# A selective-scan and feed-forward block: small statistics moved between GpSimd, VectorE and ScalarE, and the schedule laid anew

**Profile.** How to read it: one execution, slowest core, us unless ns; L and a number is a source line. 1 busy time by engine, 2 the same in 40 slices (tenths; PEclk the granted TensorE clock), 3 DMA queues, 4 the chain that set the end, 5 groups by cost and what they waited for, 6 DMA issues and landing times.

```text
span 2261.2 us, 35267 instructions
## 1 busy us (share of the span) xinstructions
PE 1999.3 (88%) x12514; PEld 1666.2 (74%) x12514; DVE 1902.4 (84%) x3365; ACT 1705.6 (75%) x3262; POOL 1914.8 (85%) x1332
## 2 busy tenths in 40 slices
PE   4586989999898998989899898989989898998887
PEld 2466687787877778787777878777777777777776
DVE  4778889798988979898897989889898997989871
ACT  4375787878878787886878788687877868788566
POOL 0689899898989989899998989989898998989960
PEclk8798999999999999999999999999999999999999
DMA  2304022040401304040130403013040310404000
GB/s 82 141 1 150 1 79 82 1 160 1 142 19 65 96 1 160 1 139 23 46 115 1 160 1 136 24 45 116 1 151 10 123 38 14 147 1 141 19 1 19
DMA packets 76160, 150.05 MB, mean 66 GB/s; under 512 B 16208, under 2 KB 42320, under 8 KB 75728
## 3 DMA queue, kind: packets, MB, share of 16 engines
q1 hardware_dynamic: 75984, 147.81, 19.7%
HBM read 138.34 MB, written 9.44 MB: 65 GB/s over the span
## 4 chain that ended last, share of the span: by engine, by line
DVE 34%; PE 28%; ACT 27%; issue 6%; POOL 4%; SPq 0%; DMA 0%; DVEq 0%; ACTq 0%; POOLq 0%
DVE ring L1255 18%; DVE psum_da L1255 5%; PE psum_f L498 5%; PE psum_f L632 5%; ACT psum_da L922 4%; PE psum_da L601 4%; PE psum_y L617 3%; PE psum_f L516 2%; ACT wide L1071 2%; PE psum_f L661 2%; ACT dt L1006 2%; DVE ring L1263 2%; POOL ring L1614 2%; ACT bcb L931 2%; ACT L1071 1%
## 5 line engine op out<-in xcount | busy, mean ns | idle before, releaser
L1621 POOL TENSOR_TENSOR ring<-ring,bcb 128x1024 f32<-128x1024 f32 x368 | 868.7, 2366 | 155.9 <-DVE state L1267 155.8
L1614 POOL TENSOR_TENSOR ring<-ws_sb,bcb 128x1024 f32<-128x1024 f32 x384 | 907.1, 2372 | 8.4 <-DMA bcb<-rows 8.4
L922 ACT ACTIVATE psum_da<-dt,a_sb 128x512 f32<-128x512 f32 x768 | 510.3, 686 | 210.1 <-DVE ring L1255 156.7
L1255 DVE TENSOR_TENSOR_SCAN ring<-psum_da,state,ring 128x512 f32<-128x512 f32 x476 | 583.8, 1268 | 58.5 <-ACT psum_da L922 57.5
L617 PE MATMUL psum_y<-ident,ring 128*128 128x128 f32 x4096 | 519.8, 275 | 19.1 <-POOL ring L1621 19.1
L617 PEld LDWEIGHTS psum_y<-ident,ring 128*128 128x128 f32 x4096 | 470.3, 142 | 85.5 <-issue 42.2
L661 PE MATMUL psum_f<-h_t,w_sb 128*128 128x256 f32 x1000 | 239.9, 386 | 31.0 <-ACT yg L960 21.4
L1255 DVE TENSOR_TENSOR_SCAN psum_da<-psum_da,state,ring 128x512 f32<-128x512 f32 x196 | 251.9, 1285 | 9.5 <-ACT psum_da L922 9.0
L1255 DVE TENSOR_TENSOR_SCAN ring<-ring,state,psum_da 128x512 f32<-128x512 f32 x168 | 205.3, 1264 | 62.7 <-ACT ring L922 55.9
L661 PEld LDWEIGHTS psum_f<-h_t,w_sb 128*128 128x128 f32 x1000 | 182.3, 191 | 70.1 <-ACT yg L960 25.0
L671 PE MATMUL psum_f<-w_sb,wide 128*128 128x257 f32 x960 | 219.8, 384 | 1.7 <-ACT wide L1071 1.1
(11 more groups left out here) (234 smaller groups left out, 3175.4 us busy)
## 6 DMA issues: line engine op xcount, KB each, us to landing
bcb<-rows SPq DMA_DIRECT2D x192, 512.0 KB, 5.3
bcb<-rows SPq DMA_DIRECT2D x64, 256.0 KB, 5.7
x_in<-x SPq DMA_DIRECT2D x17, 512.0 KB, 5.4
x<-x SPq DMA_DIRECT2D x15, 512.0 KB, 3.8
out<-x SPq DMA_DIRECT2D x15, 512.0 KB, 2.8
w_sb<-w SPq DMA_DIRECT2D x2, 1024.0 KB, 8.5
w_in_sb<-w_in SPq DMA_DIRECT2D x1, 1024.0 KB, 5.5
rows<-rows_sb SPq DMA_DIRECT2D x16, 64.0 KB, 1.6
```

The costliest lines, as they stand in the source:

```text
L922: e.activation(dst, dt_of(c, m), ACT.Exp, scale=a_sb[:, m, 2 * i + a:2 * i + a + 1]).then_inc(s_da, 1)
L1255: e.tensor_tensor_scan(dst, in0, in1, 0.0 if first(c) else state[:, m, n:n + 1], ALU.mult, ALU.add).then_inc(s_scan, 1)
L1614: e.tensor_tensor(ring[:, p % RING, :, :], wb, bcb[:, 2 * i:2 * i + 2, 0, :], ALU.mult).then_inc(s_u, 1)
L1621: e.tensor_tensor(ring[:, p % RING, :, :], ring[:, p % RING, :, :], bcb[:, 2 * i:2 * i + 2, 1, :], ALU.mult).then_inc(s_p_pool, 1)
```

**Starting point.**

- time, median of 3 runs: 2261.69 us
- the profiled execution: time, span: 2263.07 us, 2261.2 us
- granted TensorE clock, mean: 0.969
- PE, DVE, ACT, POOL busy: 1999.3, 1902.4, 1705.6, 1914.8 us
- chain that ended last: DVE 34%, PE 28%, ACT 27%, issue 6%, POOL 4%
- longest waits in total: ACT for DVE's scan 156.7 us; POOL for DVE's state 155.8 us

**Task.**

```python
def block(x):                                    # x: 2 x 4096 x 256, float32
    x = x + layernorm(mixer(layernorm(x)))
    return x + layernorm(ffn(layernorm(x)))

def mixer(x):                                    # 512 inner channels, 16 states
    x_path, z = split(x @ W_in.T); x_path = silu(x_path)
    ssm = x_path @ W_x.T                         # B_raw, C_raw (16 each), dt_in, lam_in
    Bn = rmsnorm(B_raw + B_bias, B_norm_w)       # mean square over the 16 states
    Cn = rmsnorm(C_raw + C_bias, C_norm_w)
    dt = softplus(dt_in * W_dt + b_dt); lam = sigmoid(lam_in)
    angles = cumsum(mean(dt)) * softplus(rope_freqs)
    Br, Cr = rope(Bn, angles), rope(Cn, angles)
    dA = exp(A * dt)                             # A = min(-exp(A_log), -1e-4)
    u = (1-lam)*dt*dA*Bx_prev + lam*dt*Bx        # Bx = Br * x_path
    h[t] = dA[t] * h[t-1] + u[t]                 # for each channel and state
    y = sum_over_states(h * Cr) + x_path * D
    return (y * silu(z)) @ W_out.T

def ffn(x):                                      # hidden size 1024, ternary weights
    h = gelu(layernorm(x)*g1 + b1_ @ w1q.T + b1)
    return (layernorm(h)*g2 + b2_) @ w2q.T + b2
```

**Change tried.** GpSimd's pairwise adding trees over the 16 states (for the mean squares of B and C, and for the sum of B*C) become one VectorE reduction each, the second with the sign turned by the reduction. The product -mean*rstd of two layer norms is made by ScalarE behind the factors and no longer by VectorE. ScalarE squares the mean of the hidden layer straight from PSUM, and VectorE's copy of it is dropped. DVE_PAIRS goes from 9 to 8 of the 32 pairs of a chunk. The steps and banks of nearly all work beside the scans are given anew.

```diff
--- before.py
+++ after.py
@@ -19,20 +19,20 @@
 MAGIC = float(1.5 * 2 ** 23)
 SCAN_TABLE = "natural_log_exp_and_others"
 
-DVE_PAIRS = ((2,), (1, 5), (3, 4, 6), (1, 3, 6))
+DVE_PAIRS = ((4,), (1, 6), (3, 5, 6), (1, 6))
 
 
 
 FILLS = (
-    ("lw0", -4, 1), ("lq0", -4, 2), ("lw1", 2, 2), ("lq1", 5, 2), ("lw2", 5, 1), ("lq2", 7, 2), ("lw3", 14, 0),
-    ("lq3", 16, 0), ("wt0", 1, 0), ("wt1", 7, 1), ("wt2", 15, 0), ("wt3", 21, 1), ("gt0", 14, 2), ("gt1", 19, 2),
-    ("gt2", 26, 0), ("gt3", 37, 3), ("z0", 4, 0), ("z1", 8, 1), ("z2", 8, 0), ("z3", 7, 3), ("out0", 43, 2),
-    ("out1", 41, 3), ("xt0", -22, 2), ("xt1", -22, 0), ("px0", -21, 0), ("px1", -20, 1), ("px2", -19, 2),
-    ("px3", -19, 3), ("prep_w", -20, 2), ("prep_bias", -11, 3), ("prep_mean", 3, 3), ("r34", -18, 3), ("dtp", -16, 1),
-    ("ssm", -17, 3), ("dT0", -14, 2), ("dT1", -14, 0), ("dT2", -14, 1), ("dT3", -13, 0), ("cum", -12, 1),
-    ("rowt", -8, 0), ("ncs", -8, 1), ("ht0", 46, 1), ("ht1", 47, 2), ("up00", 48, 3), ("up01", 51, 3),
-    ("up02", 49, 2), ("up03", 49, 1), ("dn0a", 54, 2), ("dn0b", 54, 3), ("up10", 53, 0), ("up11", 58, 0),
-    ("up12", 57, 1), ("up13", 61, 0), ("dn1a", 63, 1), ("dn1b", 63, 3),
+    ("lw0", -3, 1), ("lq0", -3, 2), ("lw1", -2, 1), ("lq1", 0, 2), ("lw2", 5, 1), ("lq2", 4, 2), ("lw3", 14, 0),
+    ("lq3", 16, 0), ("wt0", -3, 0), ("wt1", 9, 0), ("wt2", 14, 2), ("wt3", 22, 1), ("gt0", 14, 1), ("gt1", 19, 0),
+    ("gt2", 27, 0), ("gt3", 38, 3), ("z0", 4, 0), ("z1", 6, 1), ("z2", 8, 0), ("z3", 7, 3), ("out0", 44, 2),
+    ("out1", 41, 3), ("xt0", -21, 2), ("xt1", -21, 1), ("px0", -20, 0), ("px1", -19, 1), ("px2", -19, 2),
+    ("px3", -19, 0), ("prep_w", -20, 2), ("prep_bias", -9, 3), ("prep_mean", 2, 3), ("r34", -18, 3), ("dtp", -16, 1),
+    ("ssm", -17, 3), ("dT0", -15, 2), ("dT1", -14, 1), ("dT2", -13, 0), ("dT3", -12, 1), ("cum", -11, 1),
+    ("rowt", -8, 0), ("ncs", -8, 1), ("ht0", 47, 1), ("ht1", 47, 3), ("up00", 48, 2), ("up01", 52, 3),
+    ("up02", 48, 3), ("up03", 48, 1), ("dn0a", 54, 2), ("dn0b", 54, 3), ("up10", 52, 0), ("up11", 57, 1),
+    ("up12", 58, 1), ("up13", 60, 3), ("dn1a", 63, 1), ("dn1b", 63, 3),
 )
 
 TAIL_FILLS = (
@@ -41,29 +41,29 @@
 )
 
 PE_AT = {
-    "dn0": (54, 54, 54), "dn1": (63, 63, 65), "sq0": 55, "sq1": 66,
+    "dn0": (54, 54, 54), "dn1": (63, 64, 65), "sq0": 55, "sq1": 66,
 }
 ACT_AT = {
-    "ssm_rows": -18, "fac_x": -24, "fac_bc": -15, "fac_attn": 45, "fac_ffn": 45, "fac_hid0": 57, "fac_hid1": 67,
-    "fac_last0": 58, "fac_last1": 68, "norm_x": -23, "move_x": -22, "silu_x": -19, "lam": -10, "turned": -13,
-    "qdiag": -5, "soft": -16, "sines": -9, "rows": -8, "diag0": -6, "diag1": -3, "diag2": 3, "diag3": 3, "w0": 2,
-    "w1": 7, "w2": 16, "w3": 23, "g0": 15, "g1": 21, "g2": 26, "g3": 37, "silu_z": 8, "ffn_norm": 46, "move_h": 48,
-    "up00": 49, "up01": 51, "up02": 50, "up03": 50, "gelu0": 53, "sq0": 56, "up10": 56, "up11": 60, "up12": 58,
+    "ssm_rows": -17, "fac_x": -23, "fac_bc": -14, "fac_attn": 45, "fac_ffn": 46, "fac_hid0": 57, "fac_hid1": 67,
+    "fac_last0": 58, "fac_last1": 68, "norm_x": -23, "move_x": -21, "silu_x": -19, "lam": -13, "turned": -13,
+    "qdiag": -5, "soft": -16, "sines": -10, "rows": -8, "diag0": -4, "diag1": 0, "diag2": 5, "diag3": 2, "w0": -1,
+    "w1": 9, "w2": 16, "w3": 24, "g0": 15, "g1": 19, "g2": 28, "g3": 39, "silu_z": 8, "ffn_norm": 46, "move_h": 48,
+    "up00": 49, "up01": 52, "up02": 50, "up03": 49, "gelu0": 53, "sq0": 56, "up10": 56, "up11": 57, "up12": 59,
     "up13": 62, "gelu1": 62, "sq1": 66,
 }
 DVE_AT = {
-    "nmr_x": -24, "nmr_ffn": 46, "x_stats": -26, "ssm": -16, "sums": -12, "cum": -12, "lambda": -7, "w0": -3,
-    "q0": -3, "w1": 5, "q1": 6, "w2": 6, "q2": 8, "w3": 15, "q3": 16, "blast": 24, "attn_sum": 45, "hid0": 57,
-    "hid_out0": 58, "hid1": 67, "hid_out1": 68, "last_sum0": 60, "last_sum1": 69,
+    "x_stats": -23, "ssm": -16, "squares": -15, "cb": -8, "sums": -12, "cum": -11, "lambda": -7, "w0": -3, "q0": -2,
+    "w1": -2, "q1": 2, "w2": 6, "q2": 8, "w3": 15, "q3": 16, "blast": 17, "attn_sum": 45, "hid0": 57, "hid_out0": 58,
+    "hid1": 67, "hid_out1": 68, "last_sum0": 59, "last_sum1": 69,
 }
 POOL_AT = {
-    "bc": -17, "scale_bc": -12, "angles": -12, "rope": -9,
+    "bc": -16, "scale_bc": -14, "angles": -10, "rope": -10,
 }
 PREP_AT = {
     "abs": -20, "w1": -20, "w2": -17, "gain": -1, "bias": 2, "mean": 4,
 }
 SP_AT = {
-    "x": -26, "rows": -12, "pieces": -12, "blast": 18, "res": 47, "out": 75,
+    "x": -33, "rows": -14, "pieces": -10, "blast": 17, "res": 47, "out": 78,
 }
 
 
@@ -171,7 +171,6 @@
         sc = sb("sc", [P, NJ, 2, NF])
         bc = sb("bc", [P, NJ, NS, 2])
         bc_sq = sb("bc_sq", [P, NJ, NS, 2])
-        cb = sb("cb", [P, NJ])
         ms = sb("ms", [P, NJ, 2])
         rms = sb("rms", [P, NJ, 2])
         rope_a = sb("rope_a", [P, NJ, NF, 2])
@@ -247,7 +246,8 @@
         s_om, s_before = semaphore("s_om"), semaphore("s_before")
         s_lam_w, s_lam_q = semaphore("s_lam_w"), semaphore("s_lam_q")
         s_lam, s_ang, s_sin = semaphore("s_lam"), semaphore("s_ang"), semaphore("s_sin")
-        s_bc, s_rows, s_bcols, s_diag = semaphore("s_bc"), semaphore("s_rows"), semaphore("s_bcols"), semaphore("s_diag")
+        s_bc, s_bc_sq, s_ncb = semaphore("s_bc"), semaphore("s_bc_sq"), semaphore("s_ncb")
+        s_rows, s_bcols, s_diag = semaphore("s_rows"), semaphore("s_bcols"), semaphore("s_diag")
         s_blast = semaphore("s_blast")
 
         s_da, s_u, s_u_pe, s_scan = semaphore("s_da"), semaphore("s_u"), semaphore("s_u_pe"), semaphore("s_scan")
@@ -549,7 +549,7 @@
 
             def shift_ncb(c):
 
-                w.wait_ge(s_rows, c + 1)
+                w.wait_ge(s_ncb, c + 1)
                 w.wait_ge(s_static, 1)
                 ps = take("ncs", c)
                 e.matmul(ps[:, DIFF:DIFF + P + 1], ident[:, :], i_diff[:, :], start=True, stop=True)
@@ -835,6 +835,12 @@
                 step(e.activation(nmr2[:, 0, :], mv2[:, :, 1], ACT.Ln, scale=scale, bias=eps_sb[:, eps:eps + 1]))
                 after_step()
                 e.activation(rstd2[:, :], nmr2[:, 0, :], ACT.Exp, scale=-0.5).then_inc(s_rstd[of], 1)
+                w.wait_ge(s_rstd[of], c + 1)
+                step(e.activation(nmr2[:, 0, :], rstd2[:, :], ACT.Identity, scale=-1.0))
+                after_step()
+                for j in range(NJ):
+                    ins = e.activation(nmr2[:, 1, j:j + 1], mv2[:, j, 0:1], ACT.Identity, scale=nmr2[:, 0, j:j + 1])
+                ins.then_inc(s_nmr[of], 1)
 
             def square_factors(of, lo, tiles):
 
@@ -886,7 +892,10 @@
                 _, mv2, rstd2, nmr2 = small["hidden"]
                 sl = slice(2 * half, 2 * half + 2)
                 w.wait_ge(s_var["hidden"], 2 * c + half + 1)
-                step(e.activation(nmr2[:, 0, sl], mv2[:, sl, 0], ACT.Square))
+                for j in range(2):
+                    ins = e.activation(nmr2[:, 0, 2 * half + j:2 * half + j + 1],
+                                       psum_f[use[f"dn{half}{'ab'[j]}", c][0]][:, DM:DM + 1], ACT.Square)
+                step(ins)
                 after_step()
                 for j in range(2 * half, 2 * half + 2):
                     ins = e.activation(nmr2[:, 0, j:j + 1], nmr2[:, 0, j:j + 1], ACT.Relu, scale=-1.0, bias=mv2[:, j, 1:2])
@@ -1221,20 +1230,10 @@
                     ins = e.bn_stats(stats2[:, j, :], tiles(j))
                 step(ins)
                 after_step()
-                w.wait_ge(s_rstd[of], n - 1)
+                w.wait_ge(s_nmr[of], n - 1)
                 for j in range(NJ):
                     ins = e.bn_aggr(mv2[:, j, :], stats2[:, j, :])
                 ins.then_inc(s_var[of], 1)
-
-            def mean_factors(of, c):
-
-                _, mv2, rstd2, nmr2 = small[of]
-                w.wait_ge(s_rstd[of], c + 1)
-                w.wait_ge(s_normed[of], c)
-                for j in range(NJ):
-                    ins = e.tensor_scalar(nmr2[:, 1, j:j + 1], mv2[:, j, 0:1], rstd2[:, j:j + 1], -1.0, ALU.mult,
-                                          ALU.mult)
-                ins.then_inc(s_nmr[of], 1)
 
             def scan_pair(c, m, i):
                 p = (KE * c + m) * NP + i
@@ -1335,7 +1334,6 @@
                 w.wait_ge(s_rstd["hidden"], 2 * c + half - 1)
                 for j in range(2):
                     ps = after_full(f"dn{half}{'ab'[j]}", c)
-                    e.tensor_copy(mv2[:, 2 * half + j, 0:1], ps[:, DM:DM + 1])
                     ins = e.tensor_reduce(mv2[:, 2 * half + j, 1:2], ps[:, SQ:SQ + P], AX, ALU.add)
                 ins.then_inc(s_var["hidden"], 1)
 
@@ -1389,7 +1387,7 @@
                     ins = e.bn_stats(stats2[:, j, :], x_in[:, j, :])
                 step(ins)
                 after_step()
-                w.wait_ge(s_rstd["ffn"], TAIL)
+                w.wait_ge(s_nmr["ffn"], TAIL)
                 for j in tiles:
                     ins = e.bn_aggr(mv2[:, j, :], stats2[:, j, :])
```

(52 more changed lines are left out.)

**Estimate beforehand.** No engine bounds the kernel alone; a chunk's period is GpSimd's work plus waits for VectorE. 0.6 us less work and 0.8 us less waiting give 1.4 us a chunk, 22 us over 16 chunks: 2239 us, range 2215 to 2264.

**After the run.** The edit saved 2.6% of the run time.

The changed kernel takes 2201.89 us (median of 4 runs, 2199.45 to 2202.13); the kernel before took 2261.14 us beside it. The ratio is 0.9736, with a 95% interval of 0.9719 to 0.9752: 59 us faster.

A forecast was written before the change was run, and what follows sets the result against it.

The forecast's parts named there:

- The period is GpSimd's work plus its waits for a late VectorE.: Mid-kernel, no engine bounds alone; a chunk takes about 132 us, with 9 us of GpSimd waiting for VectorE.
- GpSimd left with 0.6 us less work: Per chunk, nine small operations with gaps take about 3.0 us off GpSimd; one returned pair costs it 2.37 us.
- GpSimd waits 0.8 us a chunk less for VectorE: Of 9 us a chunk of GpSimd waiting, 0.8 us goes, counted from 3.3 us taken off VectorE, late in bursts.
- The head and the tail lose perhaps 1 us.: Outside the 16 chunks, at the kernel's start and end, perhaps 1 us is lost.
- Faster or slower: Whole kernel: chance 0.72 of faster by over 0.2%, 0.10 of within 0.2%, 0.18 of slower by over 0.2%.
- VectorE loses 3.3 us a chunk: VectorE sheds a pair's multiplies and copies, eight 205 ns operations and four copies, gains three reductions: about 3.3 us less.
- ScalarE gains 2.4 us: Per chunk, ScalarE gains eight one-column operations, two negations and two squares, some 2.4 us, with 27 us to spare.
- TensorE keeps the gain from being larger.: TensorE's work is unchanged, 124.70 us busy of 135 mid-kernel, and limits the gain; no separate size given.
- The way to the other side: New steps put ScalarE's small work, or reductions TensorE's shift awaits, where scans wait on exp: 1 us a chunk, 2278 us.

**Why the kernel became 59 us faster, and why the forecast had 22.**

**The measured cause.** No part of the change, and no two parts, that were run made the kernel faster by more than 0.4%. The moved operations on the old steps and pairs took 2324.58 us (2.7% slower), the new steps and banks alone 2316.57 us (2.4% slower), the steps with the eight pairs 2256.30 us (0.4% faster), all three together 2201.89 us (2.6% faster). The gain is that of the moved operations on the new steps and pairs together: 54 of the 59 us, from 2256.30 to 2201.89. There a chunk became 3.1 us shorter (131.4 to 128.4), and GpSimd's work 2.9 us (2.0 us busy, 0.9 us of gaps). Yet it is not GpSimd's work alone: put back one at a time in the changed kernel, the adding trees cost 28 us (1.7 a chunk) and the mean factors, which touch VectorE and ScalarE only, 13 us. The new layout is worth 8 us by itself. With the nine old pairs in it the changed kernel took 2308.68 us, 107 us more, and the moved operations were worth 8 us.

**"The period is GpSimd's work plus its waits for a late VectorE."** Right as bookkeeping, as it would be for any engine, and wrong as a way to price a relief. A chunk went from 131.7 to 128.4 us; GpSimd's busy time rose by 0.4 us a chunk and its idle time fell by 3.8. But the moved operations alone took about 3.0 us a chunk from GpSimd, and the kernel became 60 us slower. In the profile before, the chain that ended last ran through GpSimd for only 4% of the span.

**GpSimd left with 0.6 us less work.** Right: the trees took 2.1 us and 0.9 us of gaps with them, the returned pair cost 2.37 us (mean of one product 2369 ns after). By the trace it is 0.4 us more busy time against the 0.9 us of gaps.

**GpSimd waits 0.8 us a chunk less for VectorE, out of the 3.3 us taken from VectorE.** This is the step that failed. Those waits fell by 3.8 us a chunk (142.7 to 95.4 us between 300 and 2000 us), nearly five times the 0.8 counted; a new wait of 0.9 us for ScalarE's sine leaves 3.0. The wait for the state fell by 2.0 us a chunk (116.6 to 93.6 us in that stretch). The wait for VectorE's copy of ssm, 1.6 us a chunk, was not in the sum. It stood at 18 to 19 us in the three other runs on the old steps and in none on the new ones; that GpSimd takes the copy up one step later is one reason at hand, which was not tried singly. The forecast took the waits as a fixed share of a relief and gave the new steps no gain. The runs show that the waits hang on where in the chunk the work stands: with the moved operations in place, the same pairs that give 107 us on the new steps cost 14 us on the old ones.

**"The head and the tail lose perhaps 1 us."** They gained 8.2 us: VectorE's first gating product came 6.5 us sooner, and the stretch behind the last one was 1.7 us shorter. Between the two lie 52.9 us of gain where 22 were forecast, so the chunks make 31 us of the miss, and the head and the tail most of the rest. Why they gained is open: with the moved operations alone the first such product came 3.0 us sooner, with the new layout alone 3.2 us.

**Faster or slower.** "Faster" was right, but in part by luck: every term of the sum was a relief that should have helped wherever it stood. Without the new steps and pairs those reliefs lost 60 us, and the sum had no term that tells the two cases apart.

**VectorE loses 3.3 us a chunk.** Too much: its busy time fell by 33.2 us, 2.1 us a chunk. Durations of small operations that follow each other overlap. Four mean factors of 205 ns each stood in 0.57 us together and were counted as 0.82; twice a chunk that is 0.5 of the 1.2 us. The rest was not taken apart.

**ScalarE gains 2.4 us and "has 27 us a chunk to spare".** In busy time it gained just that (1705.6 to 1744.5 us, 2.4 a chunk), by two errors that cancel. The durations add up to 2.9 us: eight operations at 282 ns where 190 to 200 were counted, two at 206, four at 156 for two at 188. But four at 282 ns stand in 0.85 us, since they overlap. The mean of 282 ns is that of an operation on one column whose scale is read from memory. The Trainium skill, page "ScalarE: Activation LUTs", section "What ACT_TABLE_LOAD costs", gives 186 ns plus 0.833 ns a column with immediate scale and bias, and about 93 ns more for each operand read per partition; by these figures that is an estimate of 280 ns here, and for these eight the trace agrees. The argument that time to spare makes such work free was wrong. With the moved operations on the old steps and the sum of B*C left on GpSimd, the factors stood 1.1 us long ahead of the silu and its table loads, and the exp behind them came that much later; the next scan waited 2.61 us for it instead of 1.01 (0.5 of the 1.6 us is VectorE being ready sooner). A share of idle time says nothing of the step in which the work is put.

**"TensorE keeps the gain from being larger."** Not borne out at this size: in 135 us of mid-kernel TensorE went from 124.70 to 127.39 us busy and did the same work in a shorter chunk. It waited more for GpSimd's products, not less: its weight loads 16.6 us between 300 and 2000 us before, and 70.1 after. Whether TensorE would stop a further gain no run shows. The granted clock was 0.99 and 1.00 in that stretch, the upper of its two levels nearly throughout, and the transposing matmuls took 275 ns in both kernels.

**The way to the other side.** The forecast saw it in the new steps, with ScalarE's small work or the reductions that TensorE waits for ahead of an exp, at 1 us a chunk. Half of that was named rightly, the small work of ScalarE, and it did its harm on the old steps. The larger wait was another one: with the moved operations alone VectorE itself stood 3.92 us before a sum of 0.22 us, until GpSimd had made the product one step before. That kernel lost 60 us (3.8 a chunk). Leaving the sum on GpSimd gave back 24 of them (2298.21 us). In the changed kernel GpSimd's rotation, which ends in this product, made one step later costs 18 us (2220.31 us). The other 37 us are seen in part at ScalarE's factors ahead of the silu, and were not taken apart further by runs.

**Why the nine old pairs cost 107 us on the new steps.** The trace of that run shows a round. VectorE is late with its state, GpSimd idles 4.03 us and then makes the angles of the next chunk late; ScalarE, whose program has the sine next, idles 3.08 us; its exp is late and VectorE idles 4.61 us before the next scan. In the changed kernel the same sine waits for nothing. The kernel with the new steps alone, its operations and nine pairs as before (2316.57 us), has the same wait before the sine, 3.1 us in each chunk, so the round does not come from the moved operations; there the nine pairs cost 60 us more than the eight. It need not come from the ninth pair either: it starts behind two pairs that stand next to each other on VectorE, 3 and 4 in the third of the chunk's four blocks of channels, a neighbourhood that the set of eight does not have; the count in that block is three in both sets. A run with nine pairs in other places would tell count from place and was not made. That this round makes all 6.7 us a chunk is not shown either. The granted clock was 0.97 there against 1.00 in the changed kernel (300 to 2000 us), and its share was not separated. The eight pairs on the old steps without the moved operations were not run.

**What to carry to other kernels.**

Where every engine goes through its program in order, a small operation is priced by what stands behind it in its engine's program at the moment its input comes, not by its duration or the engine's idle share: a 0.22 us sum held its engine for 3.9 us one step behind its producer, and on the new layout, two steps behind it, for nothing. Moving work between engines and laying the steps are one change; try an operation on a layout that gives it room before calling it bad, since here each half looked like a loss or a draw and the whole gave 2.6%. In a forecast, give the waits that a new layout may remove a wide range of their own, and look in the diff's tables first for hand-offs of one step between engines, and for work of one engine that stands back to back while another waits for it.

**What the runs showed of the hardware that was not expected.**

- Short operations in a row overlap: four on VectorE at 205 ns each took 0.57 us, four on ScalarE at 282 ns each 0.85 us.
- One VectorE reduction over 16 states, read with a stride from 128 elements to 8, took 287 ns. GpSimd's tree for it took 320, 250, 220 and 200 ns with a gap before each. The Trainium skill, page "VectorE: DVE Perf Modes", section "Rules for kernel authors", tells to expect the 1x rate of a tensor_reduce on a hot path, calls it the slowest VectorE operation and advises to consider restructuring. Against GpSimd's tree at this size the measurement decides for the reduction; another form on VectorE was not tried.
